# Attention's walk without its loop, and with each half step's maxima pair ahead of the exponentials' pair

**Trace summary.** How to read it: one execution, slowest core, us unless ns; L and a number is a source line. 1 busy time by engine, 2 the same in 40 slices (tenths; PEclk the granted TensorE clock), 3 DMA queues, 4 the chain that set the end, 5 groups by cost and what they waited for, 6 DMA issues and landing times.

```text
span 3433.0 us, 78112 instructions
## 1 busy us (share of the span) xinstructions
PE 3207.8 (93%) x25806; PEld 2412.6 (70%) x25806; DVE 2395.6 (70%) x4409; ACT 1647.8 (48%) x3112; POOL 1061.2 (31%) x1149
## 2 busy tenths in 40 slices
PE   7899999999999999999999999999797988888977
PEld 6688888888888888888888888877581222222225
DVE  6766666666666666666666666676788878888856
ACT  3434333333333433333333343344535877787885
POOL 3544334323423433432342343353440000000004
PEclk9999999999999999999999999989897989999998
DMA  3100000000000000000000000020001101101101
GB/s 117 40 18 17 31 20 17 30 17 20 17 31 20 17 31 20 17 31 17 20 17 31 20 17 31 17 87 1 1 12 24 25 19 24 25 21 24 25 1 50
DMA packets 42718, 87.17 MB, mean 25 GB/s; under 512 B 12480, under 2 KB 17280, under 8 KB 38112
## 3 DMA queue, kind: packets, MB, share of 16 engines
q1 hardware_dynamic: 42016, 83.32, 8.0%
q10 hardware_dynamic: 576, 2.10, 0.2%
HBM read 60.99 MB, written 8.39 MB: 20 GB/s over the span
## 4 chain that ended last, share of the span: by engine, by line
PE 80%; DVE 8%; issue 4%; ACT 3%; SPq 2%; POOL 2%; DMA 1%; DVEq 0%; ACTq 0%; POOLq 0%
PE psum L757 19%; PE psum L732 17%; PE psum L837 10%; PE psum L434 6%; PE psum L2020 5%; DVE m L2105 4%; PE psum L823 3%; PE psum L864 3%; PE psum L2040 3%; PE psum L818 3%; PE psum L866 3%; PE psum L1975 2%; PE psum L799 2%; SPq L2201 1%; ACT pp L2067 1%
## 5 line engine op out<-in xcount | busy, mean ns | idle before, releaser
L2105 DVE TENSOR_REDUCE m<-psum 128x1 f32<-128x1024 f32 x512 | 596.2, 1215 | 108.0 <-PE psum L1975 102.5
L996 ACT ACTIVATE kvt<-psum,w_down 128x512 f32<-128x512 f32 x256 | 176.0, 687 | 929.6 <-PE psum L757 929.6
L2067 ACT ACTIVATE pp<-psum 128x512 f32<-128x512 f32 x1024 | 556.2, 596 | 106.5 <-PE psum L2040 85.2
L1185 DVE TENSOR_TENSOR x<-psum,x 128x512 f32<-128x512 f32 x512 | 342.0, 689 | 89.6 <-PE psum L837 64.9
L2020 PE MATMUL psum<-pp,vst 128*32 128x256 f32 (+1 forms) x3840 | 335.5, 423 | 13.2 <-ACT xb L2075 11.8
L1262 POOL TENSOR_SCALAR w_raw<-w_raw,w_up 128x512 f32<-128x512 f32 x132 | 225.5, 1725 | 325.1 <-DVE w_up L1066 319.8
L757 PE MATMUL psum<-w_lo,xa_hi 128*128 128x256 f16 x2048 | 311.3, 275 | 0.0
L757 PE MATMUL psum<-w_hi,xa_lo 128*128 128x256 f16 x2048 | 307.7, 273 | 0.0
L757 PE MATMUL psum<-w_hi,xa_hi 128*128 128x256 f16 x2048 | 307.7, 273 | 0.0
L1323 POOL TENSOR_TENSOR sq<-sq,at 128x512 f32<-128x512 f32 x128 | 171.2, 1338 | 436.1 <-ACT at L1031 427.6
L2040 PEld LDWEIGHTS psum<-qst,kst 50*128 50x128 f16 x1024 | 49.5, 93 | 291.2 <-ACT pp L2067 246.1
(11 more groups left out here) (295 smaller groups left out, 7276.1 us busy)
## 6 DMA issues: line engine op xcount, KB each, us to landing
w_raw<-in_w_heads SPq DMA_DIRECT2D x33, 1024.0 KB, 4.9
ow_raw<-in_ow_heads SPq DMA_DIRECT2D x32, 256.0 KB, 2.6
qst<-qkt_hi SPq DMA_DIRECT2D x256, 32.0 KB, 1.9
x<-in_x SPq DMA_DIRECT2D x4, 1024.0 KB, 14.3
dt_tab<-in_decay SPq DMA_DIRECT2D x32, 128.0 KB, 2.0
x_kept<-x SPq DMA_DIRECT2D x4, 1024.0 KB, 4.5
x_in<-x_kept SPq DMA_DIRECT2D x4, 1024.0 KB, 9.4
qst<-qkt_lo SPq DMA_DIRECT2D x128, 32.0 KB, 2.0
```

Of the source, the lines that this page charges most:

```text
L996: act.activation(kvt[:, r, 2 * half:2 * half + 2, :, :], PKV[half].rearrange("p (c a n) -> p c a n", c=2, a=2), ACT.Silu, scale=w_down[:, ...
L1185: dve.tensor_tensor(x[:, tt, :], OUTP[c % 2][:, :], x[:, tt, :], ALU.add)\
L2067: act.activation(pp[:, 4 * (st % 2) + i, :], ST[(4 * st + i) % 3][:, :], ACT.Exp, scale=1.0 / float(np.sqrt(HD))).then_inc(sem("probs"), 1)
L2105: dve.tensor_reduce(m1[:, col:col + 1], SB[slot_of(d, i)].rearrange("p h n -> p (h n)"), AX, ALU.max).then_inc(sem("max_read"), 1)
```

**Timings so far.**

| what | us |
|---|---|
| median of 3 | 3427.74 (3427.38 to 3429.02) |
| the profiled execution | 3435.07 |
| its span | 3433.0 |
| TensorE busy | 3207.8 (93%) |
| VectorE busy | 2395.6 (70%) |
| ScalarE busy | 1647.8 (48%) |
| matmuls of `values`, L2020 | 335.5 busy, 3840 |
| matmuls of `scores`, L2040 | 206.8 busy, 1024 |
| matmuls of `score`, L1975 | 209.1 busy, 1024 |
| maxima, L2105 | 596.2 busy, 512 of 1215 ns |
| exponentials, L2067 | 556.2 busy, 1024 of 596 ns |

**Task.**

```python
x = x + 0.5 * _L0_ffn_ref(_layernorm(x), ...)
x = x + _L0_attn_ref(_layernorm(x), ...)
x = x + 0.5 * _L0_ffn_ref(_layernorm(x), ...)
x = x + 0.5 * _L1_ffn_ref(_layernorm(x), ...)
x = x + _L1_attn_ref(_layernorm(x), ...)      # the change acts here
x = x + 0.5 * _L1_ffn_ref(_layernorm(x), ...)

# _L1_attn_ref
xq = (x @ wq + bq).reshape(B, S, H, D)
xk = (x @ wk + bk).reshape(B, S, KV, D)
xv = (x @ wv + bv).reshape(B, S, KV, D)
q, k = _rope(xq, cos, sin), jnp.repeat(_rope(xk, cos, sin), REP, axis=2)
v = jnp.repeat(xv, REP, axis=2)
scores = jnp.einsum('bqhd,bkhd->bhqk', q, k) / jnp.sqrt(jnp.float32(D))
probs = jax.nn.softmax(scores, axis=-1)
out = jnp.einsum('bhqk,bkhd->bqhd', probs, v).reshape(B, S, E)
```

**Patch.** The hardware loop over the middle six key/value heads becomes a Python loop, so that their instructions are written out on every engine whose attention goes by `walk` (TensorE, ScalarE, VectorE), with constants where the loop had register values. In each half step on TensorE, `score` is issued ahead of `scores`. The work is the same.

```diff
             for st in range(-AHEAD, SPAN):
                 step(0, st)
 
-            def head(kv):
+            for kv in range(1, KV - 1):
                 for st in range(SPAN):
                     step(kv, st)
-            looped([chain] if chain else [], eng, 1, KV - 1, steps, head)
             for st in range(SPAN + 14):
                 step(KV - 1, st)
...
             def step(kv, st):
                 d, pos = (st + AHEAD) // TB, (st + AHEAD) % TB
                 for j in range(2):
+                    score(kv, d, 2 * pos + j)
                     scores(kv, st, j)
-                    score(kv, d, 2 * pos + j)
                     if j < PARTS:
                         values(kv, st - 1, j)
                 if pos == 0:
```

**Outcome.** About level: a run takes 0.31% less time than it did.

Over ten runs each the kernel with both edits took 3416.85 us (3415.93 to 3418.54), the one before 3427.56 (3422.65 to 3432.22): a ratio of 0.9969, with a 95% interval of 0.9959 to 0.9979, or 10.7 us less. The forecast was 3420 us.

A forecast was written before the change was run, and what follows sets the result against it. The prediction took a ring between TensorE and ScalarE to set attention's 2.31 us step. From 3427.7 us, -36 for the loop and +28 for the swap gave about 3420 us, range 3392 to 3450.

The forecast's parts named there:

- -36: Whole kernel: likeliest saving in us from writing out the walk, which removes six loop iterations; range -30 to -38.
- +28: Attention steps: likeliest cost in us of the swap, over about 200 of 256 steps; range +28 to +46.
- a ring that is not the one that binds: Attention's steady stretch: TensorE and ScalarE waiting on each other set the 2.31 us step; the swap makes it 2.45 to 2.54.
- five boundaries: TensorE at the loop's boundaries: 4.5 us of "issue" stops each, 22.6 in total; 6 to 7 us each with restart and refill.
- 2.31 for the step's proper length: Attention's steady stretch: a step's period, 2920.09 to 2922.40, taken as 1.65 + 0.66 us.
- a ring of 1.65 us: Second exponentials' pair to next step's values: about 1.13 us for two exponentials, the rest the pair's own run and handover.
- 0.66 us (values to second pair): TensorE, values to the step's second exponentials' pair: 0.66 us, partly slack perhaps; with the swap 0.57 + 0.23 gives 0.80.
- the maxima pair outside it: TensorE's maxima pair is issued while ScalarE works; the swap puts it between values and second pair, an estimated 0.23 us.

**Why the prediction was right on the total, and where its steps were off.**

The words used here: the attention runs in 32 units of eight steps, and a step has two half steps. In each half step TensorE issues, in the old order, a pair of matmuls for the exponentials, a pair for the maxima and a group for the values; ScalarE then takes two exponentials from the exponentials' pair. The results of those pairs go through three PSUM banks in turn.

- **The main cause.** The gain comes from taking the hardware loop away, and the swap gives three quarters of it back. With the walk written out and the old order the kernel took 3385.3 us, 42 less than the 3427.4 before; with the swap on top 3416.9, so the swap costs 31.6. The sum, a large gain less a large loss, was the right one: -36 and +28 were forecast, -42 and +31.6 measured. The total (3420 forecast, 3416.85 measured) is nearer than either term, because both were sized too small and their errors of 6 and 4 us nearly cancel. That is luck, and so is the size of each term: the -36 stood for the loop's boundaries alone, which gave 27, and 14 came from a cost that was left out; the +28 was worked out from a ring that is not the one that binds.
- **The loop's boundaries.** The forecast had five boundaries at which TensorE stops, 6 to 7 us each. Writing out TensorE's walk alone gave 27 us, 5.4 for each of five. The place was right, the size too large: TensorE's idle time with "issue" (22.6 us before, 4.5 for each) is gone then, and with only the other two engines written out it stays (21.5 us). The instruction queue moved 88 packets in the kernel before, 72 with TensorE written out and 88 again with only the other two written out. The Trainium skill, "Runtime: NRT & Kernel Launch", section "Instruction fetch mechanics", says that a taken branch whose target is out of the window held by the engine forces a fetch before execution goes on; the stops and the packet counts agree with it, but no trace shows the fetch itself. Of the 5.4 us, 4.5 are stops. The rest is not taken apart, but the clock is part of it: in the kernel before, TensorE's granted clock was 1.00 ahead of the stop of 3.16 us, and 0.57 and 0.53 behind it, near the lower of its two levels (1.2 of 2.4 GHz). The rows give a stretch, its length, the busy time of each engine, and then the granted clock, ahead of the DMA's share and GB/s.

```profile
2960.00:2968.00 8.00, 7.27 (x77) 2.43 (x73) 7.37 (x8) 6.83 (x15) 1.54 (x3) 1.00 0.01 3
2972.40:2976.00 3.60, 2.21 (x16) 0.61 (x16) 1.23 (x1) 1.08 (x2) 0.00 (x0) 0.57 0.21 46
2976.00:2980.00 4.00, 4.00 (x24) 0.53 (x20) 2.45 (x2) 2.71 (x5) 0.29 (x1) 0.53 0.24 54
```

- **What the forecast left out.** The loop on ScalarE and VectorE costs time within the steps: written out on these two alone, the kernel took 3413.0 us, 14 less than before. With these two in the loop the first exponential of a step starts 0.55 us after its pair of matmuls, in written-out code 0.46, and as the next pair waits for a bank that it frees, the step is 2.31 in place of 2.22 us. A unit that meets neither a DMA wait nor a boundary took 20.7 us with these two looped and 20.05 with all written out; over the loop's 24 units that is an estimate of 16 us, near the 14. The forecast took 2.31 for the step's proper length.
- **What bounds the step.** The forecast said: a ring of 1.65 us (second exponentials' pair, two exponentials, next step's values) and 0.66 us (values to second pair), with the maxima pair outside it. This step failed. The 1.65 was TensorE's own issue, 0.54 + 0.57 + 0.54, with a maxima pair in each 0.54. In written-out code TensorE issues without a gap, 1.11 us each half step, and the wait for a bank (0.46 to the exponential, 0.60 for it, 0.05 back) is just as long; the 0.66 was 0.57 of issue and the late exponential's 0.09. The wait of the values for the last exponential is 0.45 + 1.08 + 0.06 = 1.59 us, 0.06 short of binding in the old order.
- **Why the swap costs time nevertheless.** It takes the maxima pair (0.23) from between the second pair and the next step's values and leaves 0.31 + 0.57 + 0.23 + 0.31 = 1.42 us of issue there. The values must wait until 1.59, 0.17 more a step: 2.22 + 0.17 = 2.39 us, and 2.38 was measured. A unit of eight steps that meets no DMA wait went from 20.05 us (copies of the sums at 2881.93 and 2901.98) to 20.88 (2895.60 and 2916.48). That is less than eight times 0.17; where in the unit the rest is saved was not taken apart.
- **A smaller part, most of it the clock.** Once per head TensorE waits for the keys' DMA, in front of the first maxima pair of a unit. After the swap the exponentials' pair stands behind that wait. The seven units that hold it took 163.6 us together in the old order and 178.4 with the swap, 14.8 more, of which 5.7 is the longer step. The waits themselves are as long (18.5 and 18.6 us in all, 2.4 to 3.3 each), but the granted clock behind them is lower with the swap. In the old order three of the seven units ran at 1.00 and took 22.2 to 22.3 us, two at 0.93 took 23.4 and 23.6, two at 0.86 took 24.6 and 25.1. With the swap one ran at 0.93 (24.6 us) and six at 0.87 (25.5 to 25.8). By the old order's units a mean clock of 0.93 costs some 1.2 us and one of 0.86 some 2.4, which makes an estimate of 8 of the 9 us left. Why the clock falls more often with the swap is not shown. Two such units in the old order, then one with the swap:

```profile
2901.98:2927.07 25.09, 20.88 (x193) 5.32 (x189) 18.89 (x20) 18.59 (x36) 1.84 (x4) 0.86 0.12 26
2987.77:3010.04 22.27, 18.76 (x193) 4.90 (x189) 18.85 (x20) 18.38 (x37) 1.83 (x4) 1.00 0.13 28
...
3005.34:3030.99 25.65, 21.41 (x191) 6.02 (x189) 19.36 (x21) 18.59 (x37) 1.63 (x4) 0.87 0.11 25
```

- **The swap is not worth the same everywhere.** With the loop kept it costs 20.6 us (3447.9 against 3427.4), on written-out code 31.6: the late first exponential is hidden behind the longer wait, and the step goes from 2.31 to 2.39 us with the loop, from 2.22 to 2.39 without it.

The stop of about 3 us was not taken apart further, and how the 14 us divide between ScalarE and VectorE was not tried; that they are mostly ScalarE's is argued from the late exponentials.

**What to carry to other kernels.**

A hardware loop can cost twice, as it did here: at each boundary of the engine that paces the work (27 of the 41 us), and inside the steps, through engines that are not the busiest (14 of the 41; what in their loop delays the exponential was not isolated). A stop can cost more than its length, so read the granted clock behind it as well. When two edits come together, price each alone: here writing out the walk alone was worth 42 us, four times what both edits gave. Before an instruction is moved ahead of another, work out for every wait how much issue time lies between its cause and itself. Here 0.23 us of work was moved out of a distance that had 0.06 to spare, and the step grew by the other 0.17.

**What had not been expected of the hardware.**

- With an order that is uneven the step is longer than with the swap in both halves: maxima pairs swapped in one half only gave 2.44 us in either half, both halves 2.38, none 2.22. Pairs for the exponentials followed each other at 1.11 us at the least (0.45 to the exponential, 0.60 for it, 0.06 back), just what TensorE takes for a half step; only an even spacing meets both. The times do not show it (3417.4 and 3418.4 us against 3416.9 with both halves): the units with the DMA wait took 168.0 and 175.5 us there, against 178.4.
- Two exponentials in a row take 1.08 us, not twice 0.596: the second starts 0.50 after the first (2904.14 and 2904.64 in the kernel written out in the old order).
- With ScalarE and VectorE in the loop one exponential of four starts 0.09 us later (0.55 for 0.46 behind its pair), and ScalarE's rows show no wait for it.
- Behind a wait of the same length the granted clock was not always the same: seven waits of 2.4 to 3.3 us left units at 1.00, 0.93 and 0.86 in one and the same profile, that of the kernel written out in the old order.
